# Another bank for the inverse scales of the down rows, and another order around the first norm, while a fused RWKV and FP4 SwiGLU kernel fills its pipeline

### What is the reference?

```python
# x: (8, 1024, 512) float32
mod = (silu(c) @ wmod).reshape(8, 6, 1, -1)          # sa, ca, ga, sb, cb, gb of each sequence
h = layernorm(x) * (1 + ca) + sa                     # "first norm"
k, v, r = (h and its shifted row, mixed) @ Wk, Wv, Wr
x = x + ga * ((sigmoid(r) * wkv_scan(k, v)) @ Wo + bo)
h = layernorm(x) * (1 + cb) + sb
gate, y = fp4(h) @ fp4(w_gate).T, fp4(h) @ fp4(w_up).T
x = x + gb * (fp4(silu(gate) * y) @ fp4(w_down).T)

def fp4(x):      # blocks of 16: scale = max|x| / 6, x / scale rounded to 0, .5, 1, 1.5, 2, 3, 4, 6
    ...
```

### What does the change do?

The inverse scales of a down row move from bank 7 to the columns of bank 3 that lie behind the 384 columns of its third piece of squares. PE's transposes of the first norm no longer wait for the row's scaled product; DVE no longer waits for the modulation before row 0's inverse scales, and from row 1 on waits until ACT has copied the columns of the row before. On DVE the first norm's statistics move from behind k = 4 of the row to ahead of it. On POOL the order in a filling step was row scales, low inputs, factors; it is now factors, low inputs, row scales.

```diff
-        down_inv = ps_t[:, DOWN]
+
+        down_inv = bank[3][:, PIECES[2].stop - PIECES[2].start:][:, DOWN]
...
+                    if runs(q):
+                        ln1_factors(pool, q)
+                    if runs(later(g, 5)):
+                        low_inputs(later(g, 5), (0, 1, 2))
                     if fills(g):
                         r = j + 5
                         pool.wait_ge(wd_v, wd_done(r, 1))
                         row_scales(pool, DOWN, wd_p, lambda k: 3 * r + k)
-                    if runs(q) and not fills(g):
-                        ln1_factors(pool, q)
-                    if runs(later(g, 5)):
-                        low_inputs(later(g, 5), (0, 1, 2))
-                    if fills(g):
-
-                        ln1_factors(pool, q)
...
                     if fills(g):
-                        quantise_down(j + 5, q)
+                        ln1_stats(dve, q)
+                        quantise_down(j + 5)
...
-                def quantise_down(r, q):
+                def quantise_down(r):
...
-                        if k == 2 and r == 0:
-
-                            dve.wait_ge(mod_s, MODS)
+                        if k == 2 and r > 0:
+
+                            dve.wait_ge(wd_c, 3 * r)
                         round_row(k, down_src[r % 2], down_row, down_inv, amax_w[:, DOWN], None, None, wd_v)
-                    ln1_stats(dve, q)
...
-                        if fills(g):
-                            pe.wait_ge(wd_v, wd_done(j + 5, 4))
                         if j == -5:
                             pe.wait_ge(mod_s, MODS)
                         ln1_transpose(pe, q)
```

### What does the profiler show before the change?

The page is one execution under the profiler, slowest core; times in us unless marked ns, Lnnn a source line. Parts: engine busy times, 40 slices in busy tenths (PEclk is TensorE's granted clock), DMA queues, the critical chain, the costliest instruction groups (busy, mean ns, idle before and its releaser), DMA issues.

```text
span 2269.2 us, 51036 instructions
## 1 busy us (share of the span) xinstructions
PE 2147.6 (95%) x14272; PEld 1399.1 (62%) x14272; DVE 2079.0 (92%) x3238; ACT 1337.9 (59%) x2800; POOL 1255.8 (55%) x1805
## 2 busy tenths in 40 slices
PE   5547999999999999999999999999999999999997
PEld 2235666666666666666666666666666666666654
DVE  8878999999999999999999999999999999999875
ACT  5766656665666566656665666566656665666311
POOL 5525566555655665565556655665656556655431
PEclk9667999999999999999999999999999999999999
DMA  7310222232222222322222222222222222222221
GB/s 238 106 52 24 59 50 52 77 69 51 53 76 64 56 52 59 82 56 50 61 64 68 57 60 64 68 57 60 64 50 71 63 65 50 71 63 59 47 56 45
DMA packets 302457, 146.89 MB, mean 65 GB/s; under 512 B 266929, under 2 KB 266929, under 8 KB 301113
## 3 DMA queue, kind: packets, MB, share of 16 engines
q1 hardware_dynamic: 295200, 143.01, 25.6%
q10 hardware_dynamic: 6944, 0.29, 0.2%
HBM read 63.47 MB, written 16.86 MB: 35 GB/s over the span
## 4 chain that ended last, share of the span: by engine, by line
PE 80%; DVE 9%; issue 5%; ACT 2%; POOL 2%; DMA 1%; DVEq 0%; SPq 0%; POOLq 0%; ACTq 0%
PE bank L1290 54%; PE bank L1411 18%; PE bank L1306 6%; PE bank L281 1%; DVE amax L362 1%; DVE tq L370 1%; PE bank L751 1%; DVE nq L372 1%; DVE h L1234 1%; POOL h2l L569 1%; DVE bank L366 1%; POOL mixed L875 0%; DVE h2l L377 0%; DVE h L368 0%; DMA tab<-in_L_ffn_w_up_dram 0%
## 5 line engine op out<-in xcount | busy, mean ns | idle before, releaser
L1290 PE MATMUL bank<-w_gu,xT 128*128 128x352 f16 x5952 | 901.5, 313 | 10.0 <-DMA xT<-hxl 7.2
L1290 PEld LDWEIGHTS bank<-w_gu,xT 128*128 128x128 f16 x5952 | 582.5, 98 | 327.8 <-DMA xT<-hxl 7.6
L1290 PE MATMUL bank<-mixed,w_pr 128*128 128x256 f16 x4608 | 517.4, 274 | 0.0
L1290 PEld LDWEIGHTS bank<-mixed,w_pr 128*128 128x128 f16 x4608 | 453.1, 98 | 67.1
L1411 PE MATMUL bank<-w_dn,h2T 128*128 128x512 f16 x2112 | 470.6, 381 | 6.3 <-DMA h2T<-h2l 6.0
L1411 PEld LDWEIGHTS bank<-w_dn,h2T 128*128 128x128 f16 x2112 | 206.9, 98 | 245.7 <-DMA h2T<-h2l 9.9
L304 ACT ACTIVATE before<-bank,a_before 128x128 f32<-128x128 f32 x768 | 275.8, 482 | 19.6 <-ACT before L297 12.8
L980 ACT ACTIVATE sg<-bank 128x352 f32<-128x352 f32 x256 | 118.4, 463 | 273.4 <-PE bank L1290 271.9
L304 ACT ACTIVATE mixed<-bank,a_now 128x128 f32<-128x128 f32 x768 | 279.1, 551 | 0.0
L382 ACT ACTIVATE sq<-h 128x704 bf16<-128x704 f32 x128 | 100.8, 788 | 296.0 <-DVE h L368 295.9
L432 POOL TENSOR_SCALAR st<-st 128x1 f32<-128x1 f32 x128 | 119.0, 929 | 278.1 <-DVE st L428 274.6
(11 more groups left out here) (117 smaller groups left out, 3111.5 us busy)
## 6 DMA issues: line engine op xcount, KB each, us to landing
xa<-in_L_attn_x_dram SPq DMA_DIRECT2D x64, 256.0 KB, 2.7
x<-in_L_attn_x_dram SPq DMA_DIRECT2D x64, 256.0 KB, 2.8
out_dram<-x SPq DMA_DIRECT2D x64, 256.0 KB, 2.0
tab<-mod_dram SPq DMA_DIRECT2D x8, 1024.0 KB, 4.7
w_dn<-in_L_wmod_dram SPq DMA_DIRECT2D x4, 1024.0 KB, 7.5
h2T<-h2l SPq DMA_TRANSPOSE x256, 2.8
tab<-in_L_ffn_w_gate_dram SPq DMA_DIRECT2D x11, 256.0 KB, 3.9
tab<-in_L_ffn_w_up_dram SPq DMA_DIRECT2D x11, 256.0 KB, 4.5
```

What stands on the lines that cost most here:

```text
L1290: last = nc.tensor.matmul(out, left[k][a], right[k][b], start=(k == 0 and i == 0), stop=(k == n - 1 and i == 2))
```

### How long did it take before?

| what | us |
|---|---|
| median of three runs | 2268.7 |
| profiled execution, its time / its span | 2270.98 / 2269.2 |
| busy: PE, DVE, ACT, POOL | 2147.6 (95%), 2079.0 (92%), 1337.9, 1255.8 |
| PE busy from 105 to 126 us; granted clock | 3.61 of 21.00; 0.58 |
| PE busy from 182 to 200 us; granted clock | 18.00 of 18.00; 0.94 |
| PE busy from 212 to 230 us; granted clock | 17.05 of 18.00; 0.83 |
| PE busy from 260 to 400 us; granted clock | 140.00 of 140.00; 1.00 |
| `ln1_stats` in step -4, its two instructions | 0.69, 0.18 |
| `row_scales` in step -4, its three instructions | 0.53, 0.26, 0.35 |
| DVE's two products by the scale parts (L1226), from 100.35 in step -5 | 0.98, 1.72 |
| the same two in step -4 | 0.89, 0.89 |
| PE's 22 transposes of a row, in step -5 and in step -4 | 2.51, 1.39 |
| idle of ACT before `ln1_normal` in steps -3 and -2, ended by POOL | 1.73, 1.73 |
| the first 96 matmuls of gate and up, from 212.94 | 17.09 |

### What happened to the run time?

The edit hardly moved the run time (-0.48%).

The kernel after takes 2257.55 us, the median of five runs (2256.94 to 2258.45), against 2268.69 for the kernel before on the same chip (five runs, 2267.93 to 2270.46). The ratio is 0.9952, with a 95% interval of 0.9941 to 0.9964: faster by 11.1 us (by the interval, between 8.2 and 13.4), where 7.2 had been forecast.

A forecast was written before the change was run, and what follows sets the result against it. PE is 95% busy overall, but the fill is bound by each step's chain through DVE, POOL, ACT and PE. Gains 4.8 + 2.6 = 7.4 us gave 2261.3; with possible contention, 2261.5 us was predicted, range 2258 to 2265.5.

The forecast's parts named there:

- the bank and the waits: Removed waits of PE and on the modulation, and the new wait on the column copies: forecast to bring nothing.
- Fill to end: The fill's delay passes whole to the packed part, so what the fill gains should reach the end.
- First filling step: Step -5: normal 5.4 us earlier with factors in time; mix limited by later modulation operations, so 4.8 us gained.
- the term for POOL's three subtractions: Step -5: row scales go behind the subtractions, so DVE's two products by them start some 3.3 us later.
- Next three normals: Steps -4 to -2: 1.73 us wait removed, 0.87 lost to earlier statistics; 0.86 us gained each, 2.6 in all.
- PE's products: Key, value and receptance matmuls in the filling steps; the prediction's sum had no term for them.
- The way to slower: After the fill, lower clock makes first 96 gate and up matmuls 13.8 us longer, so 2275; slower given 0.04.

### Why was the prediction wrong in its size and right in its direction?

The main cause of the 11.1 us is POOL's order in the four steps that fill the pipeline (-5 to -2). It had made the first norm's factors behind three subtractions (the low inputs), while ACT, with nothing else to do, waited 5.48 us for them in step -5 and 1.73 us in each of the next three. With only the new order, the scales left in their old bank and under their old waits, the kernel took 2258.64 us, 9.5 less than the kernel before on that chip; with only the bank and its waits it took 2268.87 (ratio 1.0001). With the statistics moved on DVE and POOL's order left as it was, it took 2271.41, 2.7 more than before. That the bank and the waits bring nothing was in the prediction, and held within the noise. Leads below are counted in the traces from ACT's casts in step -5, since the unchanged set-up ahead of them ended 1.55 us apart.

- **Fill to end.** The prediction passed the fill's gain on whole to the end. It held: 10.27 us of lead at the scan of step -2, 10.26 at the first tile's last DVE operation, 10.88 half way, 10.16 at tile 62 of 0 to 63. Single executions can hide such a lead: with four needless matmuls in step -2, told below, one of 1.86 us at the first tile was gone at tile 62, where PE's clock had fallen to 0.6 for some 4 us shortly before.
- **First filling step: 4.8 us forecast, 5.40 measured.** The prediction had ACT's wait of 5.48 us go and DVE's modulation work, moved back by the later row scales, set the new start of the mix. That held: the normal came 5.61 us sooner behind the casts, and the modulation work, nine operations and not the five that the prediction counted, ended at 108.62 us, where the mix began at 108.65. The size was 0.6 off because the term for POOL's three subtractions was put at their old 4.03 us; they took 3.38. In the old order DVE's two products by the scales ran beside them (0.98 and 1.72 us); now those stand behind and take 0.89 each. In every trace of the old order in step -5 the subtractions took 4.03 us, and 3.38 or 3.39 in every one of the new. The Trainium skill, SBUF — State Buffer, section "Who interferes with whom", says that a DVE tensor_tensor with both inputs in SBUF contends with GpSimd's reads; these durations agree with it.
- **Next three normals: 0.86 us each forecast, 1.00, 0.99 and 1.00 measured.** The wait of 1.73 us went, and the statistics ahead of the row took back a part: the squares came 0.80 us later behind the mix in step -4, where 0.87 had been put. With the statistics moved and POOL's order left as it was, the kernel took 2271.41 us against 2268.75, with each normal about 0.78 us later: the move on DVE costs that much by itself. POOL's new order without that move was not run, so it is not shown that the move pays beside it.
- **PE's products: 0 forecast, 1.86 us measured. This is the step that failed.** The prediction's sum held every stretch from ACT's normal to the scan fixed, without a reason. They changed by 0.47, -0.25 and 1.64 us, since PE is not always granted its full clock in the fill: the 72 key, value and receptance products took 8.98 instead of 9.42 us in step -4 and 9.55 instead of 9.28 in step -3. In step -2, the last of the four, PE stood idle for 2.67 us between the projection and the first norm's transposes; the granted clock was 0.59 from 180 to 184 us, and the transposes and 72 products took 1.09 and 9.23 us. With the factors in time the idle time was 1.47 us, the clock stayed at 1.00, and they took 0.66 and 8.02. Two runs together show that it goes by what PE did ahead of them, its idle time above all. The changed kernel with the old order in step -2 alone had the same work ahead of the gap (4.76 us of projection, 4.75 without that edit), 2.44 us idle and 9.53 us of products, and took 2261.26 us, 2.6 more than the 2258.64 of the new order everywhere (on the same chip, with the scales in their old bank). The kernel before with four needless matmuls ahead of the projection had 5.42 us of work instead of 4.60, then 1.84 us idle and 8.02 us of products, and its scan came 1.61 us sooner. The levels are 1.2 and 2.4 GHz. The Trainium skill, TensorE: Matmul & The Clock Gate, section "Part 1: The HAM clock gate", says that the gate is set by how busy PE has recently been; the two runs agree.
- **The way to slower** was that the shifted work meets a lower clock behind the fill, at a price of 13.8 us. It did not come: the first 96 gate and up matmuls took 16.85 us against 17.09. The prediction named the clock but saw it only as a risk, though the same wait that it removed from ACT stood in PE's idle time, too.

In sum, 7.4 + 0.6 + 0.4 + 1.9 is 10.3 us, the lead in the traces. It lies inside the interval of the measured gain, 8.2 to 13.4 us, so the other 0.9 us may be no more than spread; no cause was shown for it. The traces show what moves single executions by as much: the unchanged set-up ended 1.55 us apart in the two, and the last 18 down matmuls, behind idle times of 1.94 and 1.92 us, took 5.75 us in the trace of the kernel before and 4.06 in the one after, and 4.06 in each of the six other traces, three of them with the old order in step -5, too. On one chip the 24 runs of the kernel before lay between 2266.62 and 2270.8 us.

### What carries over to other kernels?

On an engine that serves several chains in order, put first what another engine waits for with nothing else to do, if its inputs are there; and don't judge a move by one half alone: the earlier statistics by themselves made this kernel slower by 2.7 us, while the whole made it faster by 11.1 (the other half alone was not measured). Where PE works in bursts, don't hold a burst's duration fixed in a sum: look at the granted clock on both sides of the idle time that the change shortens, and at the work ahead of it, and give a shortened gap the price of the clock as a term of its own (here 1.6 us beside 1.0 us of wait). A range for a change in a fill should be wide enough for products whose clock rises elsewhere.

### What did the runs show of the hardware?

- Idle times of 1.47, 1.47 and 1.84 us ahead of the transposes of step -2 left the clock full through the 72 products (8.02 us in all three kernels); 2.35, 2.44, 2.58, 2.67 and 2.86 us went with products of 9.69, 9.53, 9.28, 9.23 and 9.49 us. The work ahead of the gap took 4.60 to 5.14 us in all but one of them; in the one with 1.84 us idle it was four needless matmuls longer (5.42 us), and these moved the scan of step -2 forward by 1.61 us against the same kernel without them.
- Behind idle times of 11.82, 16.57 and 12.81 us the same 72 products of step -4 took 8.98, 9.42 and 10.41 us in three kernels. A start that was 5.4 us sooner (23.64 us behind the casts instead of 29.08) lost 0.94 us again in that step. So a few microseconds gained ahead of a burst came out up to 0.94 us smaller behind it here, and up to 1.64 us larger.
